# The order in which the last two token pairs and the first expert blocks are issued

### What is the reference?

```python
# layer 0: proj = x @ W_in.T ; chunked scan ; y = rms(y) * norm_w * silu(z) ; y @ W_out.T
x = _layernorm(x + _L0_attn_ref(x, ...), axis=-1)
# mixture of experts
diff = x[:, :, None, :] - keys
logits = -jnp.sum(diff * diff, axis=-1) + jnp.einsum('bld,ed->ble', x, rw) + rb
topv, topi = jax.lax.top_k(logits, TOP_K)
w = jax.nn.softmax(topv, axis=-1)
hidden = jax.nn.gelu(jnp.einsum('bld,efd->blef', x, w1) + b1, approximate=False)
exp_out = jnp.einsum('blef,edf->bled', hidden, w2) + b2
sel = jnp.take_along_axis(exp_out, topi[..., None], axis=2)
x = _layernorm(x + jnp.sum(w[..., None] * sel, axis=2), axis=-1)
```

### What was edited?

On TensorE, VectorE and ScalarE the remaining work of pairs 6 and 7 is placed ahead of block 0 or between earlier blocks. On GpSimd `last_root` stands ahead of pair 6's sends, `last_gates` right behind them, and pair 7's sends alternate with the transfers of blocks 6 to 13 instead of 7 to 14. No computation is added or taken away.

```diff
@@ -811,18 +811,14 @@
             pe.wait_ge(s1["ds_dve"], NP)
             pe.wait_ge(s1["sm0_dve"], NT)
             pe.wait_ge(s1["sm1_dve"], NT)
+            positions(6)
+            y_transpose(7)
+            out_product(7)
             rows_transpose(Step(0, 4, 0, True))
-            moe(0)
-            positions(6)
-            rows_transpose(Step(0, 4, 2, True))
-            hidden(Step(0, 4, 1, True))
-            y_transpose(7)
-            expert_out(Step(0, 4, 0, True))
-            out_product(7)
-            for b in range(2, 9):
+            for b in range(6):
                 moe(b)
             positions(7)
-            for b in range(9, 16):
+            for b in range(6, 16):
                 moe(b)
             blocks()
             for b in range(16, 25):
@@ -1429,46 +1425,46 @@
             take_w1(Step(0, 4, 1, True))
             logits(6)
             best(6)
+            below_best(6)
             best_ids(6)
-            ids(Step(0, 4, 0, True))
-            below_best(6)
+            one_hot(6)
+            gated(7)
             pack_ids(6)
             normed(6)
-            one_hot(6)
-            gated(7)
             place(6)
             gates(6)
             slots(6)
+            res_stats(7)
+            res_moments(7)
+            last_var()
+            ids(Step(0, 4, 0, True))
+            square_sums(7)
             moe(1)
             moe(2)
-            res_stats(7)
             moe(3)
-            res_moments(7)
-            last_var()
-            moe(4)
-            moe(5)
-            square_sums(7)
             key_bias(7)
             normed(7)
             logits(7)
             best(7)
+            moe(4)
+            below_best(7)
+            best_ids(7)
+            moe(5)
+            one_hot(7)
+            pack_ids(7)
             moe(6)
-            best_ids(7)
             moe(7)
-            one_hot(7)
-            moe(8)
-            moe(9)
             place(7)
             units()
-            below_best(7)
             shifts_of()
-            moe(10)
+            moe(8)
+            slots(7)
             floats()
-            pack_ids(7)
+            moe(9)
             scans()
-            slots(7)
             cuts()
             gates(7)
+            moe(10)
             owned()
             moe(11)
             behind()
@@ -1772,18 +1768,14 @@
             yiT_copy(15)
             log_var(6)
             inv_dev(6)
-            bt_copy(Step(0, 4, 0, True))
             square(7)
-            bt_copy(Step(0, 4, 1, True))
             log_ms(7)
             inv_rms(7)
             gate_exp(6)
             act(warm[:], ones[:, 0:1], ACT.Gelu)
-            gelu(Step(0, 4, 0, True))
-            bt_copy(Step(0, 4, 2, True))
             yT_copy(7)
-            gelu(Step(0, 4, 1, True))
-            for b in range(2, 9):
+            bt_copy(Step(0, 4, 0, True))
+            for b in range(9):
                 moe(b)
 
             run_steps(ac, step3, NF - 1, 4, LO3, N3, first=9)
@@ -1882,7 +1874,6 @@
             for m_ in range(NP - 2):
                 send(m_)
 
-
             def give(b):
                 r = b.slot(RB)
                 wait_apart(po, [(s3["yw_act"], b.count()), (s3["id_dve"], b.count())], zero_out, 16)
@@ -1906,17 +1897,17 @@
             def moe(b):
                 give(Step(0, 4, b, True))
 
+            last_root()
             send(6)
-            last_root()
-            for b in range(7):
+            last_gates()
+            for b in range(6):
                 moe(b)
-            last_gates()
             ready(7)
             for i in range(2 * TOPK):
                 send_one(7, i)
-                moe(7 + i)
-
-            run_steps(po, give, NF, 4, LO3, NBLK, first=15)
+                moe(6 + i)
+
+            run_steps(po, give, NF, 4, LO3, NBLK, first=14)
 
 
 
```

### What does the profiler show before the change?

How to read it: one execution, slowest core, us unless ns; L and a number is a source line. 1 busy time by engine, 2 the same in 40 slices (tenths; PEclk the granted TensorE clock), 3 DMA queues, 4 the chain that set the end, 5 groups by cost and what they waited for, 6 DMA issues and landing times.

```text
span 390.5 us, 11577 instructions
## 1 busy us (share of the span) xinstructions
PE 304.9 (78%) x3492; PEld 273.6 (70%) x3493; DVE 185.9 (48%) x817; ACT 214.4 (55%) x763; POOL 152.9 (39%) x167
## 2 busy tenths in 40 slices
PE   4987998594857848152878938799999989999893
PEld 4975777282745627042768928799999989999762
DVE  3054477061443517131745724556555545665163
ACT  2644488053350706040636805688888868899445
POOL 4024001606043250716274665366555545633400
PEclk9956799668685968656597986899999999999998
DMA  7999000101000010102121221122222222220095
GB/s 237 239 370 419 38 3 5 57 3 47 15 31 31 10 51 5 51 24 73 38 68 45 64 71 52 53 65 76 76 65 72 70 61 64 63 54 17 18 384 141
DMA packets 25407, 32.44 MB, mean 83 GB/s; under 512 B 4315, under 2 KB 18292, under 8 KB 25104
## 3 DMA queue, kind: packets, MB, share of 16 engines
q1 hardware_dynamic: 20576, 22.38, 19.4%
q0 software_dynamic: 4352, 8.79, 6.6%
q10 hardware_dynamic: 432, 0.67, 0.6%
HBM read 20.84 MB, written 11.50 MB: 83 GB/s over the span
## 4 chain that ended last, share of the span: by engine, by line
PE 67%; issue 12%; another core or an unknown queue 7%; ACT 6%; DVE 4%; DMA 3%; ACTq 0%; POOLq 0%; DVEq 0%; POOL 0%; SPq 0%
PE bank L762 15%; PE bank L783 14%; PE bank L576 5%; PE bank L561 5%; PE bank L757 4%; PE bank L747 2%; PE bank L622 2%; PE bank L773 2%; PE bank L847 2%; ACT hs L1575 2%; PE bank L548 2%; PE bank L532 1%; PE bank L603 1%; ACT shared L1738 1%
## 5 line engine op out<-in xcount | busy, mean ns | idle before, releaser
L1831 POOL DMA_INDIRECT xrows<-rows_all,sli x64 | 62.3, 974 | 117.0 <-ACT rows_all L1648 50.0
L1889 POOL DMA_INDIRECT yrows<-shared,idi x72 | 77.0, 1070 | 73.6 <-issue 40.1
L1738 ACT ACTIVATE shared<-bank,shared 128x128 f32<-128x128 f32 x256 | 73.3, 371 | 28.9 <-PE bank L762 24.7
L783 PE MATMUL bank<-w2s,shared 128*128 x512 | 72.3, 287 | 7.6 <-ACT shared L1738 5.4
L762 PE MATMUL bank<-shared 128*128 128x128 f32 x512 | 73.0, 289 | 0.3 <-issue 0.3
L783 PEld LDWEIGHTS bank<-w2s,shared 128*128 128x128 f32 x512 | 66.5, 203 | 8.5 <-issue 8.4
L762 PEld LDWEIGHTS bank<-shared 128*128 128x128 f32 x512 | 67.0, 204 | 0.7 <-issue 0.5
L1388 DVE COPY shared<-w1s 128x644 f32 x64 | 32.4, 506 | 28.3 <-issue 28.3
L576 PE MATMUL bank<-shared 32*64 32x128 f32 x512 | 25.8, 354 | 18.0 <-DVE hx L954 9.9
L1724 ACT ACTIVATE shared<-bank 128x128 f32<-128x128 f32 x72 | 21.0, 292 | 24.7 <-remote 13.8
L747 PE MATMUL bank<-cst,shared 128*128 128x128 f32 x72 | 21.0, 291 | 16.0 <-ACT shared L1724 11.4
(11 more groups left out here) (239 smaller groups left out, 533.1 us busy)
## 6 DMA issues: line engine op xcount, KB each, us to landing
shared<-xrows SPq DMA_DIRECT2D x64, 70.0 KB
w1s<-in_w1T SPq DMA_DIRECT2D x1, 4128.0 KB, 23.1
w2s<-in_w2T SPq DMA_DIRECT2D x1, 4096.0 KB, 23.5
w1s<-yrows SPq DMA_DIRECT2D x8, 512.0 KB, 6.8
yrows<-shared,idi POOLq DMA_INDIRECT x72
xrows<-zrow SPq DMA_DIRECT2D x1, 1120.0 KB, 12.4
w1s<-in_b SPq DMA_DIRECT2D x1, 1024.0 KB, 22.5
xrows<-rows_all,sli POOLq DMA_INDIRECT x64
```

Of the source, the lines that this page charges most:

```text
L783: m = mm(out_bank(u), hT[u][:, f * P:(f + 1) * P], w2s[:, bass.ds(ex, 1), f, :], start=(f == 0), stop=(f == FB - 1))
L1738: m = act(hT[u][:, f * P:(f + 1) * P], hidden_bank(u)[:, f * P:(f + 1) * P], ACT.Gelu, bias=w[:, F + f:F + f + 1])
L1831: po.indirect_dma_start(out=xrows, out_offset=bass.IndirectOffsetOnAxis(ap=sli[:, g, k:k + 1], axis=0), in_=rows_all[:, g, :], in_offset=N ...
L1889: po.indirect_dma_start(out=yrows, out_offset=bass.IndirectOffsetOnAxis(ap=idi[r][:, 0:1], axis=0), in_=yw[r][:, :], in_offset=None, bound ...
```

### How fast was the old version?

| | |
|---|---|
| median of 3 runs | 387.83 us (386.13 to 390.32) |
| profiled execution, device time | 392.34 us |
| profiled execution, span | 390.5 us |
| TensorE busy | 304.9 us (78%) |
| ScalarE busy | 214.4 us (55%) |
| VectorE busy | 185.9 us (48%) |
| GpSimd busy | 152.9 us (39%) |
| granted TensorE clock, mean | 0.844 of full |

### Did it help?

The kernel now needs 1.6% more time.

| | before | changed |
|---|---|---|
| median of 10 runs, us | 391.04 (386.13 to 394.1) | 400.2 (393.0 to 401.77) |
| profiled execution, device time, us | 392.34 | 400.35 |
| profiled execution, span, us | 390.5 | 398.5 |
| TensorE busy, us | 304.9 | 303.9 |
| granted TensorE clock, mean | 0.844 | 0.845 |

The ratio of the changed kernel to the one before is 1.0159 (95% interval 1.0087 to 1.0231): slower by 1.6%. The ratio leaves out the slower executions of each kernel, to which both profiled ones belong, and the medians hold them all, so the medians lie further apart. The two profiled executions carry 8.0 us of difference in their spans with almost equal busy times and mean clocks, so the time went into waits. Pair five's first send starts at 173.92 us before and at 173.76 us after, so up to there the two agree within 0.2 us, and times behind it can be set side by side.

The account below looks back on a forecast made before the run. After the unchanged first wait at 178.00 us, TensorE was taken to bound the kernel, at about 2 us per block. The terms +3.0 and -0.8 us summed to +2.2 us, hence 390.0 us, range 384 to 395.

Parts of the forecast that it names:

- the sum, +2.2 us: Whole kernel: 3.0 us lost in front less 0.8 us back at pair six's sends, giving 390.0 us.
- The front loses 3 us: TensorE up to block 2: the last pair's steps ahead of block 0 start block 2's hidden layer at about 198, not 194.83.
- the wait at their end stays or gets 0.5 to 1 us shorter: Wait ending with pair six's sends: sends and blocks both shift about 3 us, so it stays, perhaps 0.5 to 1 us shorter.
- the wait from 199.25: Kernel before, 3.37 us in the chain: read as time when only GpSimd works, sending rows; it ended with pair six's sends.
- The wait for the root was on no path: Last pair's root, asked for at 197.64, run at 203.08: root first removes over 5 us of wait, but no chain step waited.
- The way to the faster side: Wait at 199.25 and TensorE's cold restart vanish: 8 us back against 3 lost, 383 us; chance of over 1% faster 0.26.

### Why was the prediction wrong?

I forecast 390.0 us, within 1% as the likeliest case, and 384 to 395 as the range; it took 400.2 us, at a ratio of 1.0159 to the kernel before (1.0087 to 1.0231). The direction of the sum, +2.2 us, was right, though one of its two terms had the wrong sign; its size was not: by the ratio the change costs about 6.2 us, by the two profiles 8.0. Another 3.2 us of the miss lie in its base, 387.83 us from three executions of the kernel before, whose median over ten is 391.04.

**Main cause.** GpSimd's new order puts pair six's sends later, onto the first expert blocks. The sends are eight indirect transfers, back to back, for about 10 us, and within such a run (in the changed kernel from 3.1 us after its start, 199.22 against 196.08) TensorE's finished work is seen late by the other engines. The change puts the last pair's root ahead of them (one GpSimd instruction that takes the inverse root of a variance), and they wait for that variance and start 4.2 us later; the waits of the chain at them grew from 5.56 to 8.36 us. This swap of two lines, made alone in the kernel before, moved the sends by 7.0 us and gave 1.0167 (1.0037 to 1.0296), with 10.53 us in one wait; in the profile, counted from pair five's first send, its end came 5.9 us later, that of the whole change 8.1. The changed order of TensorE and ScalarE, made alone, gave 1.0002 (0.994 to 1.0064), and its end came 1.2 us later.

The swap is not the only cause. With the sends ahead of the root again and the rest of the change kept, the ratio stayed at 1.0168 (1.0041 to 1.0294): VectorE's new order asks for the root ahead of block 1's gating, and VectorE then stood 7.25 us for it, until the sends were over.

**Step by step:**

- *The front loses 3 us, as the last pair's chain stands ahead of block 0.* Block 2's hidden layer came 4.4 us later than before, 199.26 us against 194.83: under-sized. It also was hardly a cost by itself. With TensorE's and ScalarE's order alone TensorE loses as much at block 2 (25.1 us behind pair five's first send against 20.9) and has all but 1.5 us of it back at block 12 (49.5 against 48.0): the sends, not moved there, ended 2.8 us after block 2's hidden layer had started, and the chain waited 4.11 us at them, less than the kernel before.
- *Pair six's sends start about 3 us later, and the wait at their end stays or gets 0.5 to 1 us shorter.* This step failed. The sends started 4.2 us later and the wait grew, from 3.37 and 2.19 us to 2.67 and 5.69 us, 2.8 us more. Both ends had not moved together: blocks started 8.7 us later, the sends' end only 3.1 us (203.06 to 206.16). TensorE went in with four hidden layers and two outputs done instead of six and four. I counted the front and the wait as two terms that partly cancel, +3.0 and -0.8 us; they measured +4.4 and +2.8 us and added, to 7.2 of the 7.6 us at block 6, and nothing later gave it back. Nor does only GpSimd work in the wait from 199.25, as I had read it: TensorE's row of block 3's output runs from 199.58 to 200.64.
- *The wait for the root was on no path, so that its early place gains nothing.* Right in the chain: VectorE's wait for the root shrank to 0.53 us and nothing was won. But the price of that place was not looked for: an instruction that waits ahead of a run of sends moves all of it, here by 4.2 us.
- *The way to the faster side, that the wait goes as the engines ask at other moments.* It did not happen; with pair six's sends put behind block 5's transfer the wait did leave its place near 199 us and came back with the sends, and that kernel took 400.02 us in its one execution.

**What stays open.** The parts do not add up, and VectorE's order was never run without TensorE's and ScalarE's. With all of GpSimd's order put back and VectorE's kept, the ratio is 1.0146 (1.0058 to 1.0234); VectorE stands 7.23 us for the root behind the sends. With this ask moved back as well, so that only VectorE's early statistics are left beside TensorE's and ScalarE's order, it is 1.0173 (1.0128 to 1.0219). In that last kernel block 1's output falls behind the wait, 31.1 us after pair five's first send, where with TensorE's and ScalarE's order alone it came at 26.0; the kernel ends 3.6 us later than that one, of some 6.7 us by the ratios. Blocks and sends both come 0.4 us later there, so against the sends nothing had moved, and why the output missed is open. So GpSimd's swap alone, and VectorE's order on top of TensorE's and ScalarE's, each cost about the whole by the ratios. With TensorE's and ScalarE's order put back and the rest of the change kept, the ratio of 1.0042 (0.9966 to 1.0118) could not be told from either side, while the profile had 6.1 us of loss in it, counted from pair five's first send. The ratio may flatter that kernel: its executions in the ratio had mean granted clocks of 0.855 to 0.872, those of the kernel before 0.841 to 0.860, and its send came at 167.8 us against 173.9.

What in the chip holds TensorE back is open too: the profile does not tell a matmul that ends late from a signal that arrives late. The Trainium skill ("Perfetto Trace Analysis", section Tensor Engine Instruction (MATMUL, LD_WEIGHTS)) says that the end of a TensorE instruction is estimated by the profiler, and that its semaphore goes out only after PSUM has acknowledged the writes. The trace agrees that the row's end is not the release: matmuls of 199.26 us with 1.06 us by the row released ScalarE at 207.64.

### What carries over to other kernels?

A run of back-to-back indirect transfers on GpSimd is a stretch in which the other engines may stand still; ask of each edit near it what the run will now lie over. A small instruction put ahead of such a run, and waiting for its own input, delays all of it (4.2 us here, 7.0 with that swap alone), so price the run's new place and not only the wait that the edit takes away. When the order of four queues is changed at once, time each queue's part alone: here the part of TensorE and ScalarE was nearly free, a swap of two lines on GpSimd cost about the whole, and VectorE's part, run only on top of the first, has no price of its own.

### What did the runs show of the hardware?

- While GpSimd issued indirect transfers back to back (0.96 us each, 0.30 us apart), TensorE's results reached the other engines late: in the changed kernel's run of eight ScalarE took up block 2's hidden layer 7.3 us after the end of its row (200.32 to 207.64), in the run of eleven, with only the swap on GpSimd, block 5's 11.8 us after it (200.98 to 212.82). The last wait over such a run mostly ended 0.5 to 1.8 us after the last transfer's row: 1.0 us (211.77 to 212.80) behind the run of eleven, 1.5 us (206.16 to 207.64) in the changed kernel. It was not so everywhere: over pair six's sends in the kernel before, which pause for 1.26 us after the third, the wait of the chain ended at 202.62, 0.4 us ahead of the last row's end, and in a run of 14 that ended at 231.33 TensorE went on at 230.56. With transfers about 1.9 us apart, as from 262 to 312 us in the kernel before, no such wait shows. The Trainium skill ("Perfetto Trace Analysis", section DMA Instruction — SWDGE (GPSIMD)) says that a GpSimd transfer's row ends when its descriptors are made and not when the data has moved; that the waits end a little behind the last row agrees with it and does not prove that the data is the cause.
- Up to pair five's first send the code was the same in all nine profiled kernels, yet that send came between 167.8 and 174.3 us. The granted clock lay differently ahead of it: from 20 to 30 us it was 0.50 to 0.52 (the level of 1.2 GHz) in the five kernels whose send came at 173.0 to 174.3 us, and 0.83 to 0.94 (mostly that of 2.4 GHz) in the four where it came at 167.8 to 171.7. Pair 0's first send already lay at 66.5 to 66.9 us in the five and at 62.4 to 65.5 in the four, so a part of the shift was there by then. A difference of spans of this size needs a common point in the trace, or the ratio of many runs.
